# One 448-column gate product for the high and low rows of a mixture of experts, its two halves added by ScalarE and VectorE

### What is the reference?

```python
B, S, D, F, E, K = (2, 512, 512, 1024, 8, 1)
def _silu_mul(gu):
    g, u = jnp.split(gu, 2, axis=-1)
    return jax.nn.silu(g) * u

def body(acc, inp):                      # one expert
    wg, wd, e = inp
    h = _silu_mul(xs @ wg)
    o = h @ wd
    mask = (ids_flat == e)[:, None]
    return (acc + jnp.where(mask, o, 0), None)
...
shared = _silu_mul(x @ shared_gate_up) @ shared_down
return (routed + shared).reshape(b, s, d)
```

### What does the change do?

The high and low rows of the first two row buffers now lie in one tile. The experts' gate product takes both in one product of 448 columns, high rows by high weights into columns 0 to 223 of the bank and low rows into 224 to 447, and then the low weights by the high rows into 0 to 223. ScalarE copies the second half to SBUF, VectorE adds the first half to it, and silu reads the sum from SBUF. The up product, the shared expert and the down product are as before.

```diff
-    k.xnT1 = [sb(f"xnT1_{p}", [P, KD, k.width[1]], F32R) for p in ("hi", "lo")]
+    xnT1 = sb("xnT1", [P, 2, KD, k.width[1]], F32R)
...
-    xnT0 = [sb(f"xnT0_{p}", [P, KD, k.width[0]], F32R)[:] for p in ("hi", "lo")]
+    xnT0 = sb("xnT0", [P, 2, KD, k.width[0]], F32R)
...
+    k.xn_both = [xnT0, xnT1]
...
+def pe_expert_gate(k, r, PE, w, n, j):
+    it, u, xs = r.it0 + n, r.u0 + n, k.xn_both[n // k.NQ % 2]
+    bank = k.bank[product_bank(r, it, j, 0)]
+    high, low = (t[:].rearrange("p (k f) -> p k f", k=k.KD)[:, :, P * j:P * j + P] for t in k.w_split[u % 3][0])
+    w.wait_ge(r.w_low, 3 * u + 1)
+    if n:
+        w.wait_ge(r.gate_summed, 2 * n + j - 1)
+    else:
+        w.wait_ge(r.silu, 2 * it)
+    for i in range(k.KD):
+        PE.matmul(bank[:, 0:2 * SLOTS].rearrange("p (x n) -> p x n", x=2), high[:, i, :], xs[:, :, i, 0:SLOTS],
+                  start=(i == 0), stop=False)
+        made = PE.matmul(bank[:, 0:SLOTS], low[:, i, :], xs[:, 0, i, 0:SLOTS], start=False, stop=(i == k.KD - 1))
+    made.then_inc(r.gu, 1)
+
+def act_copy_gate(k, r, A, w, n, j):
+    it = r.it0 + n
+    w.wait_ge(r.gu, 4 * it + 2 * j + 1)
+    w.wait_ge(r.h_low, 2 * it + j - 1)
+    A.activation(k.hidden[j][:, 0:SLOTS], k.bank[product_bank(r, it, j, 0)][:, SLOTS:2 * SLOTS],
+                 ACT.Copy).then_inc(r.gate_copied, 1)
+
+def dve_sum_gate(k, r, V, w, n, j):
+    gate = k.hidden[j][:, 0:SLOTS]
+    w.wait_ge(r.gate_copied, 2 * n + j + 1)
+    V.tensor_tensor(gate, k.bank[product_bank(r, r.it0 + n, j, 0)][:, 0:SLOTS], gate, ADD).then_inc(r.gate_summed, 1)
+
+def act_silu_expert(k, r, A, w, n, j):
+    gate = k.hidden[j][:, 0:SLOTS]
+    w.wait_ge(r.gate_summed, 2 * n + j + 1)
+    A.activation(gate, gate, ACT.Silu).then_inc(r.silu, 1)
...
 # pe_routed
-            for which in range(2):
-                pe_gate_up(k, r, PE, w, r.it0 + n, r.u0 + n, j, which, k.xnT[e % 2], SLOTS)
+            pe_expert_gate(k, r, PE, w, n, j)
+            pe_gate_up(k, r, PE, w, r.it0 + n, r.u0 + n, j, 1, k.xnT[e % 2], SLOTS)
...
 # act_routed
+        act_copy_gate(k, r, A, w, n, 0)
         if a is not None:
             act_part_high(k, r, A, w, a)
-        act_silu(k, r, A, w, r.it0 + n, 0, SLOTS)
+        act_silu_expert(k, r, A, w, n, 0)
+        act_copy_gate(k, r, A, w, n, 1)
         act_h_high(k, r, A, w, r.it0 + n, 0, SLOTS)
         if b is not None:
             act_part_high(k, r, A, w, b)
-        act_silu(k, r, A, w, r.it0 + n, 1, SLOTS)
+        act_silu_expert(k, r, A, w, n, 1)
         act_h_high(k, r, A, w, r.it0 + n, 1, SLOTS)
...
 # dve_routed
+        dve_sum_gate(k, r, V, w, n, 0)
         if a is not None:
             dve_part_low(k, r, V, w, a)
         dve_mult(k, r, V, w, r.it0 + n, 0, SLOTS)
         dve_h_low(k, r, V, w, r.it0 + n, 0, SLOTS)
+        dve_sum_gate(k, r, V, w, n, 1)
         if b is not None:
             dve_part_low(k, r, V, w, b)
```

More of the change, by code:

```diff
@@ L214, in lay_out @@
     k.w_split = [[[carve_r(P, [PART], F32R) for _ in range(2)] for _ in range(3)]]
-    k.xnT = [xnT0, [t[:] for t in k.xnT1], [carve_r(P, [KD, k.width[2]], F32R) for _ in range(2)]]
+    k.xn_both = [xnT0, xnT1]
+    k.xnT = [[t[:, x] for x in range(2)] for t in k.xn_both] + [[carve_r(P, [KD, k.width[2]], F32R) for _ in range(2)]]
     k.xnT += [[late(f"xnT_{p}{c}", [P, KD, k.width[c]], F32R)[:] for p in ("hi", "lo")] for c in range(3, NCH)]
@@ L308, in sweep_semaphores @@
     r.h_high, r.h_low, r.routed_down = (sem(f"{name}_{n}") for n in ("h_high", "h_low", "routed_down"))
+    r.gate_copied, r.gate_summed = sem(f"{name}_gate_copied"), sem(f"{name}_gate_summed")
     r.ids_in = sem(f"{name}_ids_in")
@@ L1935, in sweep_again @@
     k.G.dma_reset()
-    for s in [r.w_high, r.w_low, r.gu, r.silu, r.mult, r.h_high, r.h_low, r.routed_down, r.ids_in, r.xt_turned,
+    for s in [r.w_high, r.w_low, r.gu, r.gate_copied, r.gate_summed, r.silu, r.mult, r.h_high, r.h_low, r.routed_down, r.ids_in, r.xt_turned,
               r.xt_high, r.xt_low, r.y_added, *r.w_in, *r.rows_in, *r.residual_in, *r.y_out]:
```

### What did one profiled run look like?

How to read it: one execution, slowest core, us unless ns; L and a number is a source line. 1 busy time by engine, 2 the same in 40 slices (tenths; PEclk the granted TensorE clock), 3 DMA queues, 4 the chain that set the end, 5 groups by cost and what they waited for, 6 DMA issues and landing times. The chain is left out here.

```text
span 1001.4 us, 25609 instructions
## 1 busy us (share of the span) xinstructions
PE 975.5 (97%) x10965; PEld 809.4 (81%) x10965; DVE 655.9 (65%) x1613; ACT 530.3 (53%) x787; POOL 105.8 (11%) x116
## 2 busy tenths in 40 slices
PE   6899999999999999999889999999999999999997
PEld 4677777777777777777677999999989999999996
DVE  6778786867658668677756534444467676767663
ACT  5576666777666677666652212122245555555552
POOL 1000000000001000001032300000111233123211
PEclk9999999999999999999899999999999999999999
DMA  7643234423327443225444301010387787678761
GB/s 252 148 82 71 60 64 82 114 52 75 69 51 159 84 70 71 57 70 126 106 88 116 113 22 43 22 42 25 117 248 231 223 242 227 212 225 236 225 202 55
DMA packets 144747, 119.55 MB, mean 119 GB/s; under 512 B 85566, under 2 KB 123454, under 8 KB 144628
## 3 DMA queue, kind: packets, MB, share of 16 engines
q1 hardware_dynamic: 135204, 98.11, 38.7%
q0 software_dynamic: 6544, 16.46, 5.3%
q10 hardware_dynamic: 2880, 3.29, 1.0%
HBM read 85.52 MB, written 13.56 MB: 99 GB/s over the span
## 5 line engine op out<-in xcount | busy, mean ns | idle before, releaser
L463 PE MATMUL bank<-arena_f32r 128*128 128x512 f32 (+2 forms) x1344 | 335.7, 401 | 11.0 <-DVE arena_f32r L800 9.7
L463 PEld LDWEIGHTS bank<-arena_f32r 128*128 128x128 f32 (+2 forms) x1344 | 235.5, 181 | 78.1 <-DVE arena_f32r L757 10.2
L654 ACT ACTIVATE probs<-score_banks 128x1600 f32<-128x1600 f32 x96 | 144.7, 1507 | 71.0 <-PE score_banks L481 71.0
L1403 PE MATMUL bank<-xnT_hi,arena_f32r 128*128 128x224 f32 (+2 forms) x896 | 178.8, 294 | 0.0
L1403 PEld LDWEIGHTS bank<-xnT_hi,arena_f32r 128*128 128x128 f32 x896 | 145.5, 192 | 3.0 <-issue 0.8
L1403 PE MATMUL bank<-xnT_lo,arena_f32r 128*128 128x224 f32 (+2 forms) x448 | 131.4, 293 | 0.0
L1426 ACT ACTIVATE hT_hi<-arena_f 128x224 fp32r<-128x224 f32 (+2 forms) x96 | 42.3, 441 | 160.7 <-DVE arena_f L1437 160.7
L1437 DVE TENSOR_TENSOR arena_f<-bank,arena_f 128x224 f32<-128x224 f32 (+2 forms) x93 | 41.4, 445 | 73.5 <-PE bank L1403 73.2
L1403 PEld LDWEIGHTS bank<-xnT_lo,arena_f32r 128*128 128x128 f32 x448 | 85.8, 192 | 1.4
L496 PE MATMUL bank<-probs,values 128*17 128x100 f32 (+1 forms) x3072 | 85.1, 252 | 0.8 <-ACT probs L654 0.8
L496 PEld LDWEIGHTS bank<-probs,values 128*17 128x17 f32 (+1 forms) x3072 | 62.7, 98 | 28.4 <-issue 27.0
(11 more groups left out here) (239 smaller groups left out, 1712.9 us busy)
## 6 DMA issues: line engine op xcount, KB each, us to landing
arena_f<-L_ffn_w_gate_up SPq DMA_DIRECT2D x48, 512.0 KB, 3.7
arena_f<-L_ffn_w_down SPq DMA_DIRECT2D x24, 512.0 KB, 3.6
arena_f<-ctx SPq DMA_DIRECT2D x15, 722.0 KB, 4.2
w_raw<-L_ffn_w_gate_up SPq DMA_DIRECT2D x16, 512.0 KB, 4.2
w_raw<-L_ffn_w_down SPq DMA_DIRECT2D x8, 512.0 KB, 4.6
x_rows<-x_all SPq DMA_DIRECT2D x4, 800.0 KB
x_all<-x_rows POOLq DMA_DIRECT2D x4, 768.0 KB, 7.0
arena_f<-L_ffn_shared_gate_up SPq DMA_DIRECT2D x6, 512.0 KB, 5.2
```

Source lines behind the costliest of these rows:

```text
L463: product = PE.matmul(bank[0:rows, :], k.srcT[PLACE[t] % 2][a][:, j, 0:rows], weight, start=(m == 0), stop=(m == 11))
L654: A.activation(k.probs[n % 2][:], k.score_banks[:, :, 0:GH * k.N].rearrange("p j (r n) -> p j r n", r=GH), ACT.Exp, scale=float(HD) ** -0. ...
L1403: made = PE.matmul(bank[:, 0:width], weight[a][:, i, :], xs[x][:, i, 0:width], start=(i == 0 and n == 0), stop=(i == k.KD - 1 and n == 2))
```

### What were the times without the change?

| what | value |
|---|---|
| median of 3 runs | 1001.23 us (1001.14 to 1003.23) |
| the profiled execution, its own time | 1003.49 us |
| its span in the profile | 1001.4 us |
| busy over the span: TensorE, VectorE, ScalarE, GpSimd | 97%, 65%, 53%, 11% |
| busy from 800 to 900 us: TensorE, VectorE, ScalarE | 100.00, 68.68, 54.41 us |
| granted clock from 800 to 900 us | 1.00 |
| share of the DMA engines from 800 to 900 us | 0.75 |

### What happened to the run time?

About level: a run takes 0.4% less time than it did.

| | before | after |
|---|---|---|
| median of 8 runs each | 1001.41 us (1000.59 to 1003.23) | 998.19 us (995.14 to 999.11) |
| ratio after to before | | 0.996, 95% interval 0.9948 to 0.9971 |
| span of the profiled execution | 1001.4 us | 996.6 us |

What follows compares the result with a forecast made beforehand. TensorE was taken to bound the experts' stage; 256 merged pairs were to save 4.2 to 5 us, with under 1 us of waiting from added copies and additions, giving 997.0 us, range 995.5 to 1000.5.

Steps and rivals of the forecast that it cites:

- The price of the merged pair: Experts' gate product: one 448-column product takes about 0.206 us against 0.222 for two of 224; 4.2 to 5 us saved.
- The end follows TensorE: Experts' stage: the end closely follows the last product, so TensorE's saving comes off the end unless a new wait appears.
- The alternating chain of ScalarE and VectorE: Experts' units: copy, weight splits and additions take 7.5 us copy to copy against 8.0 a unit; under 1 us waiting.
- The rival way, in which the chain overtakes the unit: Chain exceeds unit by 0.25 us; TensorE waits in 32 units, losing 8 us against 4.5 won; 1005 us; slower: 0.09.

### Why was the prediction right, and where a step was off?

The main cause of the outcome is that a TensorE product costs about 0.02 us beside its columns, and each merged pair pays it once instead of twice. With the merging undone and the copies and additions kept, the kernel took 1001.72 us against 1002.26 for the kernel before on the same chip, and its experts' stage (TensorE's time for 31 of the 32 units) was as long as before, 260.27 us; with the merging kept and the copies and additions taken out, the kernel took 997.18 us and the stage was as long as in the changed kernel, 255.68 us. So the 4.59 us are the merging's, and the added work of two engines took nothing from them.

**The price of the merged pair: right.** The prediction interpolated a 448-column product between 224 columns (0.111 us) and 512 (0.233 us) and got a saving of 0.016 to 0.020 us a pair, 4.2 to 5 us in all. The traces show 4.59 us / 248 pairs = 0.0185 us, 4.7 us for 256. The kernel before had a nearer row than those two widths: its shared expert makes products of 448 columns (timeline of TensorE, before):

```profile
712.37 0.56 PE L1403 MATMUL bank<-xnT_hi,arena_f32r 128*128 128x448 f32 x2
712.77 0.36 PE L1403 MATMUL bank<-xnT_lo,arena_f32r 128*128 128x448 f32 x1
712.97 0.56 PE L1403 MATMUL bank<-xnT_hi,arena_f32r 128*128 128x448 f32 x2
```

Three take 0.60 us, 0.200 each. By this row 224 more columns cost 0.089 us, so 0.022 of the 0.111 us is left beside the columns; by the 512-column row it is 0.016. The granted clock was 1.00 in this stage, the 2.4 GHz level. In gate and up alone the change saved 4.99 us over 256 pairs, 0.0195 a pair; the down products took 0.2 us longer, which leaves the 0.0185. Every product brings its own weight load, so the runs do not say whether the price is the load's or the product's. The Trainium skill, "TensorE: Matmul & The Clock Gate", section "Back-to-back issue gap", gives an isolated gap of N / 2.4 plus 2.5 ns, with the remark that in a stream with weight loads the spacing is set by both; by the isolated formula a pair would have saved 2.5 ns, an estimate of 0.6 us in all. This case's traces show 18.5 ns.

**The end follows TensorE: right.** The 31 units took 4.59 us less and the span is 4.8 us shorter. The timed medians moved by 3.2 us and the ratio says 4.0, 2.9 to 5.2: the work ahead of this stage varies from run to run (the start of the measured stretch lay anywhere between 726.5 and 733.6 us in the traces of the six kernels), while the stage's length agreed to 0.01 us where two kernels should have the same. That scatter, not a loss, lies between 997.0 forecast and 998.19 measured, as far as the traces show: the stage is no shorter without the copies and additions.

**The alternating chain of ScalarE and VectorE: right that it fits, one step of its path off, size too large.** The splits of the weights alternate: ScalarE makes a part's high half, VectorE then its low half. The prediction summed 7.5 us from copy to copy and expected under 1 us of waiting in TensorE; the copies and additions caused none. In the timelines of VectorE, first before, then after, the splits of the third part of one unit and the first of the next stand as follows where no other wait falls between them:

```profile
738.52 1.23 DVE L1365 TENSOR_TENSOR wdown_lo<-arena_f,wdown_hi 128x1024 fp32r<-128x1024 f32 x1 [2.10 <-ACT wdown_hi L1358]
739.66 1.22 DVE L1365 TENSOR_TENSOR arena_f32r<-arena_f,arena_f32r 128x1024 fp32r<-128x1024 f32 x1
...
742.59 1.23 DVE L1365 TENSOR_TENSOR arena_f32r<-w_raw,arena_f32r 128x1024 fp32r<-128x1024 f32 x1 [0.56 <-ACT arena_f32r L1358]
...
745.52 2.36 DVE L1365 TENSOR_TENSOR arena_f32r<-arena_f,arena_f32r 128x1024 fp32r<-128x1024 f32 x2 [0.56 <-ACT arena_f32r L1358]
```

```profile
842.70 1.23 DVE L1368 TENSOR_TENSOR arena_f32r<-arena_f,arena_f32r 128x1024 fp32r<-128x1024 f32 x1 [0.56 <-issue]
843.84 0.38 DVE L1441 TENSOR_TENSOR arena_f<-bank,arena_f 128x224 f32<-128x224 f32 x1
844.14 1.22 DVE L1368 TENSOR_TENSOR arena_f32r<-arena_f,arena_f32r 128x1024 fp32r<-128x1024 f32 x1
...
847.07 1.23 DVE L1368 TENSOR_TENSOR arena_f32r<-arena_f,arena_f32r 128x1024 fp32r<-128x1024 f32 x1 [0.26 <-ACT arena_f32r L1361]
...
850.01 1.23 DVE L1368 TENSOR_TENSOR wdown_lo<-w_raw,wdown_hi 128x1024 fp32r<-128x1024 f32 x1 [0.56 <-ACT wdown_hi L1361]
```

Before they start 1.14 us apart, after 1.44, with one addition between them; the other two distances are 2.93 each before, 2.93 and 2.94 after. The chain went from 7.00 to 7.31 us in a unit of 7.98, and the change lengthened it by one addition, 0.30 us: the ScalarE copies and the second block's addition fall into waits that were there anyway. The step that the prediction had off is the turn from one unit to the next. It let the chain run there through the copy and the high half of the next split on ScalarE; it runs through the third low half and the addition on VectorE. Timelines of ScalarE and of VectorE, after:

```profile
761.43 0.36 ACT L1434 ACTIVATE arena_f<-bank 128x224 f32<-128x224 f32 x1
761.69 1.06 ACT L1361 ACTIVATE arena_f32r<-w_raw 128x1024 fp32r<-128x1024 f32 x1
```

```profile
761.43 1.23 DVE L1368 TENSOR_TENSOR wdown_lo<-arena_f,wdown_hi 128x1024 fp32r<-128x1024 f32 x1 [0.56 <-ACT wdown_hi L1361]
762.58 0.38 DVE L1441 TENSOR_TENSOR arena_f<-bank,arena_f 128x224 f32<-128x224 f32 x1
762.88 1.21 DVE L1368 TENSOR_TENSOR arena_f32r<-w_raw,arena_f32r 128x1024 fp32r<-128x1024 f32 x1
```

ScalarE's copy and high half end at 762.75, and VectorE, busy since 761.43, takes up the low half at 762.88. The two ways differ by only 0.1 us, so the size came out near for another reason than the one given. The 7.5 us were too long because the prediction added recorded durations, and consecutive instructions of an engine overlap by about 0.1 us.

**The rival way, in which the chain overtakes the unit (1005 us): not reached, but near.** The lead of the up weights' low part over its first product was about 3.3 us at the tightest place of each expert before, from the second expert on (1.1 in the first). After, timelines of VectorE and of TensorE:

```profile
839.76 1.23 DVE L1368 TENSOR_TENSOR arena_f32r<-w_raw,arena_f32r 128x1024 fp32r<-128x1024 f32 x1 [0.26 <-ACT arena_f32r L1361]
```

```profile
842.60 0.61 PE L1406 MATMUL bank<-xnT,arena_f32r 128*128 128x224 f32 x4
```

The split ends at 840.99, so 842.60 - 840.99 = 1.6 us are left (0.4 in the first expert). With each copy and addition made twice the lead fell to about 0.1 us, TensorE began to wait for exactly that part, and the stage grew by 0.82 us. The chain was then 7.61 us in a plain unit, still less than TensorE's 7.98; but over an expert's four units, in which VectorE also adds the residual and splits the next expert's rows, it was 32.79 us against TensorE's 32.69.

### What carries over to other kernels?

Where TensorE is busy throughout, two products with the same weights and 224 columns are worth making one of 448: here 18.5 ns a pair, 4.7 us in all. What the merging left to other engines was free here because their alternating chain stayed shorter than TensorE's work; compare the two over the whole period that repeats (here the four units of an expert), find the chain by the distance between starts in the timeline rather than by adding durations, and see how early the part arrives that TensorE needs next. Before interpolating a price, look for the same shape elsewhere in the trace. For a gain of half a per cent, the length of the stage in the trace is a sharper measure than the time of the whole kernel.

### What did the runs show of the hardware?

- The moving operand of the merged product is two pieces of 224 columns, a buffer apart. Its next product starts 0.214 us behind it on average, and the one behind that after 0.101, together 0.315; a contiguous 448-column product and a 224-column one, each among its like, come to 0.200 + 0.111 = 0.311. So the two pieces cost at most a few ns.
- Consecutive instructions overlap: two additions recorded at 0.38 us each start 0.30 us apart on VectorE.
- The saving of a merged pair repeats: 4.99 us in gate and up for the gate's 256 pairs, 5.17 for the up product's, with the same widths. The down products between them took 0.21 us longer than before in the first case and 0.06 with both merged, for a reason that stays open.
